# The adjacency matrix is taken in quarters of a row tile instead of halves

**Profile.** The page is one execution under the profiler, slowest core; times in us unless marked ns, Lnnn a source line. Parts: engine busy times, 40 slices in busy tenths (PEclk is TensorE's granted clock), DMA queues, the critical chain, the costliest instruction groups (busy, mean ns, idle before and its releaser), DMA issues.

```text
span 920.1 us, 16042 instructions
## 1 busy us (share of the span) xinstructions
PE 860.2 (93%) x5830; PEld 572.9 (62%) x5830; DVE 616.9 (67%) x1638; ACT 354.5 (39%) x408; POOL 29.3 (3%) x43
## 2 busy tenths in 40 slices
PE   5887899899999999989989979999999999999995
PEld 4763556566667667767767757776455555555553
DVE  3777666786687687777787697778464465464454
ACT  4979556556556446445444432121101101101100
POOL 1110000000000000000000000000000000000000
PEclk9998999999999999999999989999999999999998
DMA  8742899886767897997999998673000000000000
GB/s 296 253 166 62 210 309 284 233 226 191 226 177 225 229 233 203 256 248 201 258 246 264 251 248 163 142 146 74 1 1 23 23 0 23 23 9 14 23 23 23
DMA packets 210569, 142.75 MB, mean 155 GB/s; under 512 B 131280, under 2 KB 202320, under 8 KB 202320
## 3 DMA queue, kind: packets, MB, share of 16 engines
q1 hardware_dynamic: 208448, 140.54, 57.6%
q10 hardware_dynamic: 2064, 1.44, 0.5%
HBM read 76.94 MB, written 33.55 MB: 120 GB/s over the span
## 4 chain that ended last, share of the span: by engine, by line
issue 89%; DVE 3%; PE 3%; ACT 2%; DMA 1%; POOL 1%; SPq 0%; POOLq 0%; DVEq 0%; ACTq 0%
DMA exps_split<-in_x_dram 1%; PE ps L442 1%; DVE values L924 1%; ACT edges L697 1%; ACT square_junk L679 1%; ACT similar L687 1%; PE ps L489 1%; DVE exps_split L955 1%; PE ps L508 0%; DMA Ph<-in_L_gnn_W_dram 0%; PE ps L431 0%; DVE mask L844 0%; DVE Ph L979 0%; SPq L288 0%; DVE Pl L979 0%
## 5 line engine op out<-in xcount | busy, mean ns | idle before, releaser
L531 PE MATMUL ps<-values,Ph 128*128 128x257 f16 x1024 | 280.8, 274 | 18.7 <-DVE mixed L996 16.6
L533 PE MATMUL ps<-values,Ph 128*128 128x256 f16 x1024 | 281.5, 275 | 0.0
L535 PE MATMUL ps<-values,Pl 128*128 128x257 f16 x1024 | 279.7, 273 | 0.0
L576 PE MATMUL ps<-mask,values 128*128 128x512 f16 x1024 | 224.9, 379 | 1.2 <-DVE mask L873 1.2
L508 PE MATMUL ps<-similar 128*128 128x512 f16 x864 | 202.6, 384 | 12.3 <-DVE exps_split L955 10.3
L576 PEld LDWEIGHTS ps<-mask,values 128*128 128x128 f16 (+1 forms) x1024 | 99.6, 98 | 117.5 <-issue 1.3
L873 DVE TENSOR_SCALAR mask<-words 128x512 uint16<-128x512 uint16 (+1 forms) x512 | 126.4, 287 | 51.8 <-PE ps L576 50.9
L734 ACT ACTIVATE ps<-ps,exp_bias 128x1024 f32<-128x1024 f32 (+1 forms) x80 | 80.0, 1000 | 197.7 <-PE ps L508 197.7
L508 PEld LDWEIGHTS ps<-similar 128*128 128x128 f16 x864 | 84.3, 98 | 102.6 <-DVE exps_split L955 13.2
L955 DVE TENSOR_TENSOR exps_split<-ps,exps_split 128x1024 f16<-128x1024 f32 (+1 forms) x80 | 89.2, 1115 | 80.0 <-ACT exps_split L743 79.5
L697 ACT ACTIVATE edges<-adj_in,minus_half 128x2048 uint8<-128x2048 int32 x64 | 128.5, 2008 | 6.0 <-DMA adj_in<-in_adj_dram 6.0
(11 more groups left out here) (109 smaller groups left out, 523.7 us busy)
## 6 DMA issues: line engine op xcount, KB each, us to landing
adj_in<-in_adj_dram SPq DMA_DIRECT2D x64, 1024.0 KB, 5.5
kept_exps<-exps_split SPq DMA_DIRECT2D x112, 256.0 KB, 3.4
X<-in_x_dram SPq DMA_DIRECT2D x4, 1024.0 KB, 8.4
out_dram<-similar SPq DMA_DIRECT2D x8, 512.0 KB, 2.9
exps_split<-in_x_dram SPq DMA_DIRECT2D x4, 512.0 KB, 4.7
mirror_in<-in_x_dram SPq DMA_DIRECT2D x4, 512.0 KB, 6.8
mirror_in<-kept_exps SPq DMA_TRANSPOSE x112, 4.8
mixed<-in_L_gnn_W_comb_dram ACTq DMA_DIRECT2D x1, 512.0 KB, 13.3
```

What stands on the lines that cost most here:

```text
L531: nc.tensor.matmul(out_ps[:, t, 0:D + 1], hi, row[:, 0:D + 1], start=first and kk == 0, stop=False, skip_group_check=True)
L533: nc.tensor.matmul(out_ps[:, t, 0:D], hi, row[:, LOW:LOW + D], start=False, stop=False, skip_group_check=True)
L535: last = nc.tensor.matmul(out_ps[:, t, 0:D + 1], lo, row[:, 0:D + 1], start=False, stop=end and kk == 1, skip_group_check=True)
L576: last = nc.tensor.matmul(ps[:, k, :], x1s[:, ds(jb, 1), at:at + P].rearrange("p o n -> p (o n)"), mask16[:, b, :], start=first and b == 0 ...
```

**Old kernel.**

| | us |
|---|---|
| median of 3 runs | 922.42 |
| lowest and highest | 921.89 and 927.31 |
| the profiled execution | 921.89 |
| its span in the profile | 920.1 |
| PE busy | 860.2 |
| DVE busy | 616.9 |
| ACT busy | 354.5 |

**Task.**

```python
def _L0_gnn_ref(h, adj, W):
    Wh = h @ W.T
    norms = jnp.linalg.norm(Wh, axis=1, keepdims=True)
    sim = Wh @ Wh.T / (norms * norms.T + EPS)
    mask = (adj > 0) | jnp.eye(N, dtype=bool)
    alpha = jax.nn.softmax(jnp.where(mask, sim, -jnp.inf), axis=1)
    return alpha @ Wh

def _L1_gnn_ref(x, adj, W_self, b_self, W_nb, b_nb, W_comb, b_comb):
    mask = (adj > 0).astype(x.dtype)
    deg = jnp.sum(mask, axis=1, keepdims=True)
    agg = mask @ x / jnp.maximum(deg, 1.0)
    self_f = x @ W_self + b_self
    nb_f = agg @ W_nb + b_nb
    return jax.nn.relu(jnp.concatenate([self_f, nb_f], axis=-1) @ W_comb + b_comb)

x = _layernorm(x + _L0_gnn_ref(x, adj, W0), axis=-1)
return _layernorm(x + _L1_gnn_ref(x, adj, ...), axis=-1)
```

**Patch.** Halves of a row tile become quarters.

A piece of `adj` is 128 x 1024 instead of 128 x 2048, for the load and for Sign alike. There are still two buffers, each of half the size. Four degree sums instead of two are kept for a row tile. The prologue takes 16 quarters in place of 8 halves, two where one stood; in the attention one quarter stands behind nearly every unit where one half stood behind every second.

```diff
-HALF = N // 2
+QUARTER = N // 4
...
-PROLOGUE = 2 * SUB
-def halves_until(n):
-    return min(PROLOGUE + (n + min(AHEAD, AHEAD * n // UPS)) // 2, 2 * NT)
+PROLOGUE = 4 * SUB
+def quarters_until(n):
+    return min(PROLOGUE + n + min(AHEAD, AHEAD * n // UPS), 4 * NT)
...
-        adj_in = sb("adj_in", [P, 2, HALF], i32)
+        adj_in = sb("adj_in", [P, 2, QUARTER], i32)
...
-        degree = sb("degree", [P, NT, 2], f32)
+        degree = sb("degree", [P, NT, 4], f32)
...
             def load_adj(tile, r):
-                sp.dma_start(adj_in[:, r, :],
-                             adj[ds(tile * P, P), r * HALF:(r + 1) * HALF]).then_inc(adj_ready[r], 16)
+                sp.dma_start(adj_in[:, r % 2, :],
+                             adj[ds(tile * P, P), r * QUARTER:(r + 1) * QUARTER]).then_inc(adj_ready[r % 2], 16)
             def next_adj(tile, r):
-                sp.wait_ge(signed, half(tile, r))
-                load_adj(tile + 1, r)
+                sp.wait_ge(signed, quarter(tile, r))
+                load_adj(tile if r < 2 else tile + 1, (r + 2) % 4)
...
             for g in range(2, NS):
                 stage_x(g, g % 2)
-                next_adj((g - 2) // 2, g % 2)
+                next_adj((g - 2) // 2, 2 * (g % 2))
+                next_adj((g - 2) // 2, 2 * (g % 2) + 1)
...
             def take_signs(tile, r):
-                act.wait_ge(adj_ready[r], 16 * (tile + 1))
+                act.wait_ge(adj_ready[r % 2], 16 * (2 * tile + r // 2) + 16)
                 if r == 0:
                     since(act, packed, tile - 1)
-                nc.scalar.activation(edges[:, tile % 2, r * HALF:(r + 1) * HALF], adj_in[:, r, :], ACT.Sign,
+                nc.scalar.activation(edges[:, tile % 2, r * QUARTER:(r + 1) * QUARTER], adj_in[:, r % 2, :], ACT.Sign,
                                      bias=minus_half[:, 0:1], accum_out=degree[:, tile, r:r + 1]).then_inc(signed, 1)
...
                 for odd in range(2):
                     g = 2 * i + 1 + odd
-                    take_signs(i + odd, 1 - odd)
+                    take_signs(i + odd, 2 - 2 * odd)
+                    take_signs(i + odd, 3 - 2 * odd)
                     keep_wh(g, 1 - odd)
                     keep_unit(g - 1)
...
-                    for tile, r in halves_packed(s, c, k):
-                        take_signs(tile, r)
+                    for tile, q in quarters_packed(s, c, k):
+                        take_signs(tile, q)
```

More of the change, by code:

```diff
@@ L129, in gnn_kernel @@
         x1T = late[:, 1024:2048].bitcast(f16).rearrange("p (h k n) -> p h k n", h=2, k=KD)
-        Ms = adj_in[:, 0, 0:N // 4].bitcast(f16).rearrange("p (m h k d) -> p m h k d", m=2, h=2, k=KD)
+        Ms = adj_in[:, 0, :].bitcast(f16).rearrange("p (m h k d) -> p m h k d", m=2, h=2, k=KD)
         feat = late[:, 2048:3072].rearrange("p (t d) -> p t d", d=D)
@@ L233, in computed_before, with quarters_packed @@
             return NC * sum(units_computed(i) for i in range(s)) + units_computed(s) * c + k
-        def halves_packed(s, c, k):
+        def quarters_packed(s, c, k):
             n = unit_at(s, c, k)
-            return [(q // 2, q % 2) for q in range(halves_until(n), halves_until(n + 1))]
+            return [(q // 4, q % 4) for q in range(quarters_until(n), quarters_until(n + 1))]
         def tiles_finished(s, c, k):
-            return [tile for tile, r in halves_packed(s, c, k) if r == 1]
+            return [tile for tile, r in quarters_packed(s, c, k) if r == 3]
         VALUE_ORDER = [0] + list(range(NS - 1, 0, -1))
@@ L260, in unit_at, with quarter @@
             return UPS * s + UNITS * c + k
-        def half(tile, r):
-            return 2 * tile + r + 1
+        def quarter(tile, r):
+            return 4 * tile + r + 1
         @block.sync
@@ L296, in _ @@
                 stage_x(g, g % 2)
-                next_adj((g - 2) // 2, g % 2)
+                next_adj((g - 2) // 2, 2 * (g % 2))
+                next_adj((g - 2) // 2, 2 * (g % 2) + 1)
                 if g % 2:
                     move_words((g - 3) // 2)
-            for r in range(2):
+            for r in range(4):
                 next_adj(NS // 2 - 1, r)
@@ L340, in traffic @@
                         load_x(2 * (c - 1) + k // 2)
-                    for tile, r in halves_packed(s, c, k):
-                        if tile < NT - 1:
-                            next_adj(tile, r)
+                    for tile, q in quarters_packed(s, c, k):
+                        if not (tile == NT - 1 and q >= 2):
+                            next_adj(tile, q)
                     if k + 2 < UNITS and not mirrored(s, k):
@@ L691, in take_signs @@
             def take_signs(tile, r):
-                act.wait_ge(adj_ready[r], 16 * (tile + 1))
+                act.wait_ge(adj_ready[r % 2], 16 * (2 * tile + r // 2) + 16)
                 if r == 0:
                     since(act, packed, tile - 1)
-                nc.scalar.activation(edges[:, tile % 2, r * HALF:(r + 1) * HALF], adj_in[:, r, :], ACT.Sign,
+                nc.scalar.activation(edges[:, tile % 2, r * QUARTER:(r + 1) * QUARTER], adj_in[:, r % 2, :], ACT.Sign,
                                      bias=minus_half[:, 0:1], accum_out=degree[:, tile, r:r + 1]).then_inc(signed, 1)
             act.wait_ge(consts, 1)
-            take_signs(0, 0)
+            for r in range(2):
+                take_signs(0, r)
             keep_wh(0, 0)
@@ L706, in _ @@
                     g = 2 * i + 1 + odd
-                    take_signs(i + odd, 1 - odd)
+                    take_signs(i + odd, 2 - 2 * odd)
+                    take_signs(i + odd, 3 - 2 * odd)
                     keep_wh(g, 1 - odd)
                     keep_unit(g - 1)
-            take_signs(SUB - 1, 1)
+            take_signs(SUB - 1, 2)
+            take_signs(SUB - 1, 3)
             keep_wh(NS - 1, 1)
@@ L786, in _ @@
             nc.scalar.mul(x1s[:, NT - SUB:NT, 0:D], X[:, NT - SUB:NT, :], X1_SCALE).then_inc(x1_hi, 1)
-            act.wait_ge(signed, 2 * NT)
+            act.wait_ge(signed, 4 * NT)
             act.wait_ge(mscale_done, 1)
@@ L851, in pack_row @@
                 pairs = lanes[:, :, 0, :].rearrange("p (a e) w -> p a e w", e=2)
-                dve.wait_ge(signed, 2 * tile + 2)
+                dve.wait_ge(signed, 4 * tile + 4)
                 nc.vector.scalar_tensor_tensor(lanes[:, :, 0, :], lanes[:, :, 1, :], 1, lanes[:, :, 0, :],
@@ L1092, in _ @@
                                     ALU.mult).then_inc(mscale_done, 1)
-            dve.wait_ge(signed, 2 * NT)
+            dve.wait_ge(signed, 4 * NT)
             nc.vector.tensor_reduce(out=rdeg[:], in_=degree[:], op=ALU.add, axis=AX.X).then_inc(deg_sum, 1)
```

**Effect.** Change in run time: +1.7%.

| | before | with the change |
|---|---|---|
| median | 924.12 us (4 runs) | 939.18 us (4 runs) |
| lowest and highest | 921.89 and 927.31 | 936.80 and 941.93 |
| ratio, 95% interval | | 1.0166 [1.0139, 1.0192] |
| the profiled execution | 921.89 us | 936.49 us |
| its span | 920.1 us | 934.7 us |

The kernel became slower by 1.7%, some 15 us. In the changed kernel the lines stand one to four further down: L697 is now L698, L734 is L738, L743 is L747, L955 is L959, L996 is L1000.

What follows compares the result with a forecast made beforehand. The prediction took TensorE to bound the kernel, busy 860.2 of 920.1 us. It summed 922.4 - 4 (attention savings) + 2.8 (prologue cost) = 921 us, no change, with a range of 913 to 931 us.

Steps and rivals of the forecast that it cites:

- The step that failed: Loads in prologue and attention: half their lead lost, one group or two units ahead; nothing added in the likeliest case.
- Savings from finer pieces: In the attention, exponentials stand less long behind a Sign, shortening some TensorE waits: 2 to 6 us saved, 4 likeliest.
- Price of a quarter's Sign: On ScalarE, at most 1.27 us with sum read against a half's 2.19 us; 0.35 us more for each half.
- For the prologue 2.8 us: Eight halves in the prologue, where ScalarE is busiest but for TensorE, add 2.8 us, most counted on the path.
- The strongest way to the other side: Late quarters: ScalarE waits some 2 us in six prologue groups, attention exponentials slip; 936 us, slower by over 1%: 0.19.

**Why the prediction was wrong.**

The prediction said 921 us and no change, within 913 to 931 us. Measured were 939.2 us, 1.7% slower.

**The main cause.** The number of `adj` buffers stayed at two while their size was halved. A piece is loaded when the one two places ahead of it is signed, so each load was asked for two units ahead instead of four. ScalarE's waits for `adj` rose from 6.0 to 107.4 us, 86.2 us of them in row blocks 5 to 7, where 12.4 of the 14.6 us between the two profiled spans were lost, and where exponentials stood behind such a wait TensorE ran dry. With four quarter buffers and nothing else changed against the changed kernel, the waits were 5.0 us and the kernel took 920.5 us, 0.4% less than with halves (ratio 0.9960, 0.9933 to 0.9987). With halves and the lead cut to two units it took 948.6 us, 2.4% more than before; but this kernel lost 24.4 us by the end of row block 1 and only 3.4 us in row blocks 5 to 7, with 73.1 us of waiting for `adj` there. So a short lead alone costs time, but why the changed kernel loses more than this one in row blocks 5 to 7 is not shown.

**The step that failed.** The prediction did see that the loads lose half their lead, and priced it at nothing: a load of 1 MB took 5.5 us, ScalarE waited 6.0 us in total, and "a quarter should land sooner, within the lead of one group". It did land sooner, in 4.7 us. But landing starts at the issue, and the issue stands in SyncE's order. In the stretch where the loss is, one buffer was free at 458.8 us, the load was issued at 465.4 us behind two transposed loads, a store and another transpose, and its Sign began at 469.9 us. From release to use it took 11 us. In row blocks 5 to 7 the DMA engines were also busy 0.99 of the time (0.98 before the change); in row blocks 2 to 4, at 0.86, ScalarE waited only 4.6 us for quarters. Against this the two exponentials of a row of four units give ScalarE little slack: from block 5 on four quarters fall to each such row, and two buffers need two trips for them. The total of 6.0 us of waiting in the profile before was a measure of slack at the old lead and said nothing on half of it.

The Trainium skill's page "DMA: Bandwidth & Descriptors", section "Rules for kernel authors", says to issue a DMA early and wait on its semaphore late. The traces agree: the same loads cost 107.4 us of waiting asked for two units ahead, and 5.0 us asked for four units ahead.

**Savings from finer pieces: 4 us forecast, none came.** An exponential was to stand less long behind a Sign. With Sign taken in quarters but halves loaded, and the lead nearly kept, the ratio was 1.0003 (0.9978 to 1.0027), and TensorE's waits for the low half stayed at 10.1 us (10.3 us before). Only with small loads and the full lead did they fall, to 4.7 us, and the time by 0.4%, which is 3.7 us: the size that was forecast, but for this kernel it takes four buffers. The traces place it in row block 1, where ScalarE waits for stores of exponentials to land: 24.0 us with small loads, 30.0 us with loads of halves, and a store landed 6.1 us after its issue instead of 6.7 us, at the longest 7.9 instead of 10.6. From the first similarity to the end of row block 1 it took 100.6 us instead of 107.8. Over the whole kernel the stores landed later with small loads (4.5 us, not 3.3). So that small loads let the stores through where it counts fits the traces, from one execution each, and was not tested alone.

**Price of a quarter's Sign: about right.** It was bounded by 1.27 us in place of 2.19 us. From start to start behind it the traces show 1.14 us and 2.00 us, so a pair costs 0.28 us more than a half, where 0.35 us were forecast. ScalarE was busy 21.8 us longer in all. For the prologue 2.8 us were forecast; the first similarity started 1.8 us later in the profile (72.56 and 74.36 us), but single executions scatter by more than that there: another kernel with the same instructions up to that point started it at 81.01 us.

**The strongest way to the other side** that the prediction named was quarters landing late, in the prologue and before exponentials in the attention, at 936 us; slower by over 1% got a chance of 0.19. Its second half came true, exponentials behind late pieces in the attention. Its first half did not: in the prologue ScalarE waited 1.3 us for quarters, not some 2 us in each of six groups. So 936 us lay near the measured time partly by luck.

**Where the waits turned into time.** ScalarE waited 101 us more, and the kernel lost 15. Most of the waits filled time in which ScalarE would have waited for TensorE's similarities (197.7 us before, 107.9 us after). TensorE paid at the changes of row block above all, 24.6 us instead of 16.6, since it cannot start a block before VectorE has read the old sums, and that read stood behind an exponential that stood behind a late quarter. With the quarters moved in pairs to behind odd units, the kernel still took 939.4 us (ratio 1.0124, 1.0064 to 1.0184), and in its one trace row blocks 5 to 7 got back 4.0 of their 12.4 us; the places of the Signs are at most a smaller part, as no difference in time to the changed kernel is shown. The 14.6 us by which the profiled span grew are 10.4 us in which TensorE idled and 4.2 us in which it was busy longer, for the same 5830 matmuls: after its longest waits it ran them at the lower clock, 0.42 us for a matmul that takes 0.27 us otherwise.

How a quarter's lateness divides between SyncE's order and the transfer stays open. With ScalarE issuing the loads itself, right behind the Sign that frees the buffer, it still waited 78.3 us for them and the kernel took 955.4 us. So asking at once was not enough; but each issue took 0.33 us of ScalarE, the loads went through another queue, and other transfers came later too.

**What to carry to other kernels.**

When pieces of a stream are made smaller, keep the bytes in flight, not the number of buffers: the lead of a load is the number of buffers times the time per piece. Judge the lead that remains by the whole trip, from the release of the buffer through the issuing queue's other work to the landing, and in the stretch where the transfers are densest (here row blocks 5 to 7). The median landing time, and the small wait total of a kernel that has the lead, both miss it.

**What the runs showed of the hardware.**

The changed kernel's stretches around the 8.08 us wait at the change from block 5 to 6 (us, then busy time of each engine, granted clock as a share, DMA share, GB/s; the engines are PE, PEld, DVE, ACT and POOL):

```profile
464.00:469.00 5.00, 5.00 (x48) 4.32 (x45) 3.79 (x9) 2.94 (x4) 0.00 (x0) 1.00 0.89 219
469.00:477.00 8.00, 0.20 (x2) 0.00 (x0) 5.74 (x17) 4.75 (x8) 0.00 (x0) 0.80 1.01 239
477.00:482.00 5.00, 4.72 (x27) 3.42 (x28) 4.89 (x19) 0.00 (x0) 0.00 (x0) 0.64 1.21 222
```

TensorE was full at 2.4 GHz until 469 us, did next to nothing for 8 us (0.20 us busy), in which the granted clock fell to a mean of 0.80, and was then granted 0.64 over the next 5 us, so part of them at 1.2 GHz; the first matmuls after the wait took up to 0.42 us instead of 0.27 us. The kernel before waited 2.44 us at this place and was granted 1.00 in the 6 us from 470 us. Row of the kernel before:

```profile
470.00:476.00 6.00, 6.00 (x43) 3.86 (x43) 5.83 (x24) 0.53 (x1) 0.89 (x1) 1.00 1.36 213
```

So the wait of 8.08 us cost more than its length, and that of 2.44 us did not.

A Sign of 1024 columns took 1.15 us where one of 2048 took 2.00 us, so by an estimate about 0.30 us of each do not depend on the columns (2 x 1.15 - 2.00, if the rest grows with the columns).

With the `adj` loads moved to ScalarE's queue the other transfers landed later: a store of exponentials 5.7 us after its issue, against 4.4 us when all came from SyncE. An issue took ScalarE 0.33 us. The Trainium skill's page "DMA: Bandwidth & Descriptors", section "Rules for kernel authors", says that spreading DMAs over several issuing engines does not add bandwidth, since they all run on the same 16 DMA engines. The runs agree so far as they go: the mean rate was 150 GB/s with the loads on ScalarE's queue and 153 GB/s with them on SyncE's. As the bytes are the same, this says no more than that the first kernel took longer.
